# Key and value mean by eight products on the raw weights, a mean moved ahead of an expert, and low halves of weight chunks left by products

### Which function is being tuned?

```python
h = 2 * Re(sum over modes of x-coefficients * exp(dtA * t))      # tokenizer: 32 rows, 64 heads, 1024 steps
h = concatenate([broadcast(cls_tok), h], axis=1)                 # 65 tokens of 1024 for each of 32 rows
h = h + attn(layernorm(h), Wq, bq, Wk, bk, Wv, bv)               # k, v of 8 groups, q of 32 heads
h = h + ffn(layernorm(h), W, bias, A, Bf, coeffs, scales)        # x @ W.T + bias + sum of 16 low-rank experts
return h

# what the kernel makes of the weights before any token can use them
# stage = W.T + sum_e coeffs_e * scales_e * A_e.T @ Bf_e.T, less its mean over the input rows -> fh + fl
# wsum  = [Wq summed over 4 heads | Wk | Wv], less its mean over the input rows             -> wh + wl
# each as a high half (fp32r) and a low half, which is the rest
```

### Which lines change?

- The key and value mean is made of 8 products with ones on the raw weights (4 before the first `less_mean`, 4 later). GpSimd's two pair sums, which cut them to 4 products, are gone.
- `mean` and half of the key and value mean stand ahead of the third expert.
- Chunks 1 to 5 get their low halves by products; before it was chunks 3 to 5. VectorE subtracts for chunk 0, 6 and 7 only.
- The bank pairs are dealt anew (`BANKS`), and the maps of powers go through F instead of T.
- VectorE splits the class token right after the sines instead of after the last centring. GpSimd takes two of the six `part_low`, VectorE four, and GpSimd starts its two only when VectorE has finished the first group's powers.
- Chunk 4 moves behind the first group's `h_transposed`, and chunk 6 behind the first group's query and key products. In the first two groups the order of ScalarE and VectorE follows that; `h_whole` and `h_high` are `h_transposed` of ScalarE in two halves.

```diff
@@ -33,13 +33,13 @@
-BANKS = [0, 1, 2, 3, 1, 3, 2, 3]
+BANKS = [0, 1, 0, 1, 3, 0, 3, 2]
 PARTS = [("kv", 3), ("kv", 2), ("kv", 1), ("kv", 0), ("q", 0), ("q", 1)]
-BY_POOL = [0, 1, 4]
-TURNED = [3, 4, 5]
-OPEN = 3
+BY_POOL = [0, 1]
+TURNED = [1, 2, 3, 4, 5]
+OPEN = 2
 def held_by(n):
...
@@ -384,10 +382,10 @@
                         sp.dma_start(stage[:, ks, :], wt.rearrange("(a k) n -> a k n", k=K)[:, ks, :]).then_inc(wt_in[i], 16)
                     sp.dma_start(wsum[:, :, GD:], wkv.rearrange("(a k) n -> a k n", k=K)).then_inc(wkv_in, 16)
                     sp.dma_start(part[:, :, :], maps).then_inc(maps_in, 16)
+                    sp.dma_start(clst[:, :], cls.rearrange("(a k) -> a k", k=K)).then_inc(clst_in, 16)
                     for k in range(RING):
                         load_wq(k)
                     load_x(1)
-                    sp.dma_start(clst[:, :], cls.rearrange("(a k) -> a k", k=K)).then_inc(cls_in, 16)
                     sp.dma_start(cls_htok[:, :, :].rearrange("p k a -> p (k a)"), cls_row.partition_broadcast(P)).then_inc(cls_in, 16)
                     sp.dma_start(bq_raw[:, :], bq.partition_broadcast(P)).then_inc(small_in, 16)
                     for k in range(RING, K):
...
@@ -442,10 +440,6 @@
                     pool.wait_ge(const_in, 16)
                     g.tensor_copy(VB[:, :, :, G], mask_v.unsqueeze(1).to_broadcast([P, B * S, R])).then_inc(s["filled"], 1)
-                    pool.wait_ge(wkv_in, 16)
-                    for i, pair in enumerate(kv_pairs):
-                        link0(g.tensor_tensor(pair, wsum[:, 4 * i:4 * i + 2, GD:], wsum[:, 4 * i + 2:4 * i + 4, GD:], ALU.add))
-                    pool.sem_inc(kv_summed, 1)
                     sm = lambda i: small[:, i, :]
                     pool.wait_ge(z_copied, 1)
...
@@ -587,11 +581,13 @@
                     term(1)
                     pool.wait_ge(parts_copied, 2)
                     first_powers()
+                    pool.wait_ge(s["powers_ready"], 1)
                     for n in BY_POOL:
                         part_low(n)
+                    pool.wait_ge(part_lo, len(PARTS) - len(BY_POOL))
                     query_bias()
+                    scale_first(0, cls_var1, cls_rs1)
                     term(2)
-                    scale_first(0, cls_var1, cls_rs1)
                     powers_first(2)
                     powers_second(2)
                     scale_first(1)
...
@@ -732,9 +738,12 @@
                     if n < OPEN:
                         act.wait_ge(opened, 1)
                     if banks[BANKS[n]] is F:
-                        act.wait_ge(mean_lo, 1)
-                    if n == 6:
-                        act.wait_ge(centred, len(PARTS))
+                        act.wait_ge(parts_copied, 2)
+                    if n == 5:
+                        act.wait_ge(s["whole_done"], 1)
+                    if n == 7:
+                        act.wait_ge(s["htok_ready"], 1)
                     a_.activation(bank, src, ACT.Copy).then_inc(seeded, 1)
                 def high(n):
...
@@ -772,17 +781,17 @@
                 def copy_low_powers():
                     act.wait_ge(mapped, 1)
-                    a_.activation(z[:, :, :], T[:, 512:512 + 2 * H].rearrange("p (i n) -> p i n", i=2), ACT.Copy).then_inc(z_copied, 1)
-                    a_.activation(vv[:, :, :, :], T[:, 0:512].rearrange("p (i h b) -> p i h b", i=2, h=HEAD), ACT.Copy).then_inc(v_copied, 1)
+                    a_.activation(z[:, :, :], F[:, 512:512 + 2 * H].rearrange("p (i n) -> p i n", i=2), ACT.Copy).then_inc(z_copied, 1)
+                    a_.activation(vv[:, :, :, :], F[:, 0:512].rearrange("p (i h b) -> p i h b", i=2, h=HEAD), ACT.Copy).then_inc(v_copied, 1)
                 def copy_high_powers():
                     act.wait_ge(mapped, 2)
                     a_.activation(tab[:, first, T_AR:].rearrange("p h (i a) -> p i h a", i=2),
-                                  T[:, 512:1024].rearrange("p (i h a) -> p i h a", i=2, h=HEAD), ACT.Copy).then_inc(parts_copied, 1)
+                                  F[:, 512:1024].rearrange("p (i h a) -> p i h a", i=2, h=HEAD), ACT.Copy).then_inc(parts_copied, 1)
                 def copy_turned_powers():
                     act.wait_ge(mapped, 3)
-                    a_.activation(tab[:, first, T_B2:T_AR], T[:, 0:512].rearrange("p (h b) -> p h b", h=HEAD), ACT.Copy).then_inc(parts_copied, 1)
+                    a_.activation(tab[:, first, T_B2:T_AR], F[:, 0:512].rearrange("p (h b) -> p h b", h=HEAD), ACT.Copy).then_inc(parts_copied, 1)
                 def setup():
                     act.wait_ge(ones_ready, 1)
...
@@ -799,26 +808,25 @@
                                       bias=gate[:, 4 + q:5 + q]).then_inc(lora_scaled, 1)
                     seed(0)
                     seed(1)
-                    seed(2)
                     waves()
                     turns_sine()
                     mean_high()
                     sine()
-                    seed(3)
                     high(0)
                     high(1)
+                    copy_low_powers()
+                    seed(2)
+                    low_copied(1)
+                    seed(3)
+                    copy_high_powers()
+                    copy_turned_powers()
+                    seed(4)
                     high(2)
-                    seed(4)
-                    copy_low_powers()
+                    low_copied(2)
+                    part_high(0)
+                    part_high(1)
                     high(3)
                     low_copied(3)
-                    seed(5)
-                    high(4)
-                    copy_high_powers()
-                    copy_turned_powers()
-                    low_copied(4)
-                    part_high(0)
-                    part_high(1)
                     part_high(2)
                     part_high(3)
                     part_high(4)
...
@@ -840,22 +848,27 @@
                 def start():
                     setup()
+                    h_whole(1, 1)
+                    seed(5)
+                    high(4)
+                    h_high(1, 1)
+                    low_copied(4)
                     seed(6)
-                    h_transposed(1, 1)
                     high(5)
-                    high(6)
                     low_copied(5)
+                    h_by_token(1, htok[1])
                     seed(7)
-                    h_by_token(1, htok[1])
                     cls_keys()
                     cls_values()
                     cls_exponential()
+                    high(6)
                     high(7)
-                    h_transposed(2, 0)
+                    h_whole(2, 0)
                     keys(1)
+                    h_high(2, 0)
                     h_by_token(2, htok[0])
+                    exponential(1)
                     values(1)
-                    exponential(1)
                     attended_hi(1, 1)
                     keys(2)
                     values(2)
...
@@ -1095,6 +1109,10 @@
                                 m = mm(bank[:, 512 * o:512 * o + 512], neg[:, :], neg[:, 0:1].to_broadcast([N, 512]), start=True, stop=True)
                     m.then_inc(opened, 1)
+                    for _ in range(times):
+                        for o in range(2):
+                            mm(F[:, 512 * o:512 * o + 512], neg[:, :], neg[:, 0:1].to_broadcast([N, 512]), start=True, stop=True)
                 def mean():
                     pe.wait_ge(ksum_ready, 1)
                     for o in range(2):
@@ -1104,32 +1122,33 @@
                 def low_powers():
                     pe.wait_ge(maps_in, 16)
                     pe.wait_ge(base_ready, 3)
-                    pe.wait_ge(unit_lo, 1)
+                    pe.wait_ge(mean_lo, 1)
                     to_parts(3, arg[:, :, Z_V:], 0)
                     to_parts(4, arg[:, :, Z_V:], 256)
                     to_parts(1, small[:, 7, :], 512)
                     to_parts(2, small[:, 7, :], 512 + H).then_inc(mapped, 1)
-                def kv_mean():
-                    pe.wait_ge(unit_lo, 3)
-                    pe.wait_ge(kv_summed, 1)
-                    for i in range(4):
-                        m = mm(HT[:, 0:512], ones[:, :], kv_pairs[i // 2][:, i % 2, :], start=(i == 0), stop=(i == 3), skip_group_check=True)
-                    m.then_inc(mean_done, 1)
+                def kv_mean(ks):
+                    pe.wait_ge(wkv_in, 16)
+                    for k in ks:
+                        m = mm(HT[:, 0:512], ones[:, :], wsum[:, k, GD:], start=(k == 0), stop=(k == K - 1), skip_group_check=True)
+                    if K - 1 in ks:
+                        m.then_inc(mean_done, 1)
                 def high_powers():
                     pe.wait_ge(z_copied, 1)
                     to_parts(1, arg[:, :, Z_A:Z_V], 512)
                     to_parts(2, arg[:, :, Z_A:Z_V], 768).then_inc(mapped, 1)
-                def q_mean():
-                    for k in range(K):
```

(100 more changed lines are left out.)

### What did one profiled run look like?

The page is one execution under the profiler, slowest core; times in us unless marked ns, Lnnn a source line. Parts: engine busy times, 40 slices in busy tenths (PEclk is TensorE's granted clock), DMA queues, the critical chain, the costliest instruction groups (busy, mean ns, idle before and its releaser), DMA issues.

```text
span 522.1 us, 11361 instructions
## 1 busy us (share of the span) xinstructions
PE 499.4 (96%) x4599; PEld 457.9 (88%) x4599; DVE 403.3 (77%) x513; ACT 220.5 (42%) x294; POOL 250.0 (48%) x196
## 2 busy tenths in 40 slices
PE   4989889889999999999999999999999999999997
PEld 2435487879999999999999999999999999999997
DVE  6999974698878786768886776777777879796684
ACT  5356634625251646261615552525252525243520
POOL 0138960416775737386757283616171525250324
PEclk9989989999999999999999999999999999999999
DMA  8983002020303030303030302121212121212111
GB/s 341 405 312 100 11 4 49 5 41 22 72 15 78 14 79 12 83 10 83 10 81 12 69 24 63 32 62 33 62 31 62 31 55 35 51 30 49 34 41 52
DMA packets 50397, 34.68 MB, mean 66 GB/s; under 512 B 35984, under 2 KB 44560, under 8 KB 49840
## 3 DMA queue, kind: packets, MB, share of 16 engines
q1 hardware_dynamic: 50064, 33.79, 22.9%
q10 hardware_dynamic: 288, 0.26, 0.2%
HBM read 21.30 MB, written 12.75 MB: 65 GB/s over the span
## 4 chain that ended last, share of the span: by engine, by line
PE 84%; DVE 10%; DMA 2%; issue 2%; ACT 2%; DVEq 0%; SPq 0%; ACTq 0%
PE F L907 30%; PE Q L907 26%; PE T L925 6%; PE T L971 5%; PE HT L934 3%; PE F L1061 2%; PE Q L1030 1%; PE F L1007 1%; PE HT L1061 1%; DVE pm L1277 1%; PE F L1018 1%; PE T L1061 1%; PE T L1020 1%; DMA lora_a<-in_fa 1%; DVE pm L1253 1%
## 5 line engine op out<-in xcount | busy, mean ns | idle before, releaser
L907 PE MATMUL F<-fh,hh 128*128 128x256 f32 x504 | 104.3, 287 | 0.0
L907 PE MATMUL F<-fl,hh 128*128 128x256 f32 x504 | 101.6, 282 | 0.0
L907 PE MATMUL Q<-wh,hh 128*128 128x256 f32 x384 | 89.0, 297 | 0.0
L556 POOL TENSOR_TENSOR QA<-qkc,cst 128x1024 f32<-128x1024 f32 x16 | 34.8, 2173 | 103.8 <-DMA qkc<-qk_scratch 90.6
L907 PE MATMUL Q<-wl,hh 128*128 128x256 f32 x384 | 83.1, 282 | 0.0
L907 PEld LDWEIGHTS F<-fh,hh 128*128 128x128 f32 x504 | 77.7, 189 | 1.6
L907 PEld LDWEIGHTS F<-fl,hh 128*128 128x128 f32 x504 | 77.8, 189 | 0.0
L713 ACT ACTIVATE hh<-hw 128x512 fp32r<-128x512 f32 x32 | 20.2, 632 | 115.9 <-DVE hw L1375 114.5
L907 PE MATMUL F<-fh,hl 128*128 128x256 f32 x504 | 67.7, 287 | 0.0
L907 PEld LDWEIGHTS Q<-wh,hh 128*128 128x128 f32 x384 | 63.4, 189 | 1.1
L907 PEld LDWEIGHTS F<-fh,hl 128*128 128x128 f32 x504 | 63.2, 189 | 0.7
(11 more groups left out here) (250 smaller groups left out, 920.2 us busy)
## 6 DMA issues: line engine op xcount, KB each, us to landing
out_rows<-E SPq DMA_DIRECT2D x60, 128.0 KB, 2.1
stage<-in_wt SPq DMA_DIRECT2D x4, 1024.0 KB, 12.1
ring<-in_wq SPq DMA_DIRECT2D x8, 512.0 KB, 12.2
qk_scratch<-qk SPq DMA_DIRECT2D x16, 256.0 KB, 3.0
qkc<-qk_scratch SPq DMA_DIRECT2D x16, 256.0 KB, 2.6
wsum<-in_wkv SPq DMA_DIRECT2D x1, 2048.0 KB, 19.8
xc<-in_x SPq DMA_DIRECT2D x32, 64.0 KB, 2.3
lora_a<-in_fa SPq DMA_DIRECT2D x1, 1024.0 KB, 5.2
```

What stands on the lines that cost most here:

```text
L556: g.tensor_tensor(QA[:, :, :, :], qkc[:, 0, :, :].unsqueeze(2).to_broadcast([P, B, R, D]), mask_q.unsqueeze(1).unsqueeze(3).to_broadcast([ ...
L907: m = mm(dst[:, at:at + 256], take(t, k), a[:, k, cols.start + at:cols.start + at + 256], start=(n == 0 and at == 0), stop=(n == 3 * K - 1 ...
```

### How long did it take before?

| | |
|---|---|
| median of 3 executions | 521.97 us (521.87 to 522.34) |
| the profiled execution's own time, its span | 523.93 us, 522.1 us |
| mean granted TensorE clock | 0.993 |
| busy: PE, DVE, ACT, POOL | 96%, 77%, 42%, 48% of the span |
| chain that ended last | PE 84%, DVE 10%, DMA 2%, issue 2%, ACT 2% |
| PE busy in 0 to 110 us | 92.51 us |
| first 13 us slices, PE in tenths | 4 9 8 9 8 8 9, then 9 |

### What was expected?

TensorE was taken to hold the kernel behind the first 110 us, so its queue's gain there counts: 4.4 + 1 + 1.5 - 2.4 - 1.5 - 1.6 - 1.8 - 0.7 - 1 - 1.5, about -3.5, taken as -3: 519.0 us, range 516.5 to 521.3.

### What happened to the run time?

About level: a run takes 0.31% less time than it did.

| | before | after |
|---|---|---|
| median of 20 executions each | 522.21 us | 520.53 us |
| ratio, 95% interval | 1 | 0.9969 (0.9958 to 0.9980) |
| the profiled execution's own time, its span | 523.93, 522.1 us | 519.90, 518.1 us |
| TensorE's granted clock in the profiled execution | 0.993 | 0.999 |
| first product of the first group's output starts | 111.50 us | 108.62 us |

The change made the kernel 0.31% faster, 1.6 us (1.0 to 2.2). So a difference between the two traces is more than the change brought on the whole. Of their 4.0 us, 2.9 are there when the first group's output starts; the other 1.1 come behind it, in the part that the change left as it was, and no run looks into them.

A forecast was written before the change was run, and what follows sets the result against it.

The forecast's parts named there:

- The removed waits against the added work: First 110 us, TensorE's queue: 4.4 us of added products and 2.5 us of new waits against 8 us removed.
- +4.4 us of added products: TensorE's queue: four more fp32 products with ones, 3.50 us, and two with minus identity, 0.46 us a chunk, all on the path.
- the new waits for ScalarE's high halves: TensorE: a new wait of about 1.5 us for chunk 4's high half comes in.
- the new wait ahead of the mean: TensorE: a new wait of about 1 us comes ahead of the mean.
- the wait at the start: Start of the kernel: 0.7 us of TensorE's time goes.
- The first attention's waits: First attention: some 1.5 us go, as the powers and low parts come earlier.
- the three waits of 2.4, 1.8 and 1.6 us: TensorE's waits for the mean's low half, before the class token's products and before the first transposed product: all go.
- VectorE's relief: VectorE drops two subtractions and moves the class token's split; powers and low parts come some 6 to 8 us earlier.
- The mean's low half sooner: Without the pair sum beside VectorE's 3.25 us step and with the mean one expert earlier, about 2.6 us sooner.
- The clock: TensorE: less idling keeps the clock up, -1.5 us where it fell to 0.83, and about 1 us of slow clock later.
- The strongest way to the other side: About 524 us: added products paid in full, only the early 2.4 us come back; slower by over 0.2%: 0.08.
- its condition: The reordered tail leaves TensorE waiting for the parts as long as before.

The follow-up runs named there:

- only the front of the change: Kernel before with the row mean ahead of the third expert and eight key and value mean products at the old place, no pair sums: 519.97 us, ratio 0.9959.

### Why was the prediction right on the direction and range, and where its sum was off?

**The main cause.** The change is 1.6 us faster because, in most executions, TensorE's clock no longer falls to its lower level (1.2 of 2.4 GHz) behind an early wait. Before, TensorE waited 2.4 us for the low half of the row mean, and behind that wait the granted clock was 0.79 on average from 30 to 38 us, with 0.50, the lower level, from 32 to 34; in the profiled execution it was 0.79 again from 65 to 73 us. In the trace of after, four products fill the wait and the clock is 1.00 in both stretches. Over all executions the mean clock rose from 0.9952 to 0.9990, which is 2.0 us of 520: none of 42 executions of the old kernel had more than 0.997, and 15 of 20 of the new one had 0.999 or 1.00. It was shown from two sides. Three products of zeros put into the wait of the old kernel, 2.6 us of work that changes nothing, made it 1.7 us faster (520.16 us), and the gain is in the executions whose clock stayed up: 8 at 1.00 took 519.8 us, 4 at 0.996 or 0.997 took 522.6. And the changed kernel with GpSimd's pair sums back and only four products for the key and value mean, none of them in the wait, waited 4.5 us there, had a mean clock of 0.9904 and took 524.76 us.

The Trainium skill, "TensorE: Matmul & The Clock Gate", section "Part 1: The HAM clock gate", says that the engine's clock is gated to half when the engine has not been busy, and that where it changes varies between executions of one kernel. The old kernel agrees, with 0.50 from 32 to 34 us behind the wait, and with executions that differ: their clocks were 0.997 in 16 of 42, 0.996 in 9 and 0.993 in 17, with median times of 521.7, 522.6 and 523.5 us.

**The removed waits against the added work: this step missed.** The prediction set +4.4 us of added products and 2.5 us of new waits against 8 us of waits and start removed: -1.1 us without the clock. The added work was right or a little short (3.43 us for the four products; 0.47 to 0.70 for each with minus identity, forecast at 0.46). The waits, without the first load, fell only from 11.0 to 7.0 us, which leaves +0.4 to +0.8 us. The terms that were mis-sized: the new waits for ScalarE's high halves were 2.4 us, not 1.5, since ScalarE ran from 45.6 to 60 us with one gap of 0.9 us; the new wait ahead of the mean 1.4, not 1.0; and the wait at the start gave back 0.5, not 0.7. The first attention's waits fell by 1.5 us, and the three waits of 2.4, 1.8 and 1.6 us went, as forecast. So the reordered tail earned nothing that can be measured: the old kernel with only the front of the change, without the new banks, low halves and tail, took 519.97 us (its two later waits fell from 1.6 and 1.8 us to 0.8 and 0.4 all the same), and the changed kernel with two low halves given back to VectorE took 519.91 us.

**VectorE's relief: a little more than forecast, and worth little.** The prediction had the first group's powers and the low parts 6 to 8 us sooner. The powers came 8.2 us sooner (46.7 instead of 54.9 us) and VectorE's low parts 8.9 us (58.1 instead of 67.0). But the first transposed product started only 3.9 us sooner (51.0 instead of 54.9), and the class token's products 4.0 us, with one 4.1 us chunk pushed behind them: TensorE's own queue held them. The largest single part, the class token's split moved away from GpSimd, brought 1.0 us when it was moved alone.

**The mean's low half sooner: right.** It was forecast 2.6 us sooner and came 3.0 us sooner, 0.4 of it because the first load came that much earlier in this trace. The gain is 1.22 us instead of 3.25 for the step beside GpSimd's pair sum. The Trainium skill, "SBUF — State Buffer", section "Who interferes with whom", says that a VectorE operation with two inputs in SBUF contends with a GpSimd operation that reads SBUF; this case's trace agrees, with 3.25 against 1.22 us.

**The clock: named, but taken as two small terms.** The prediction gave it 2.5 us of its sum, read from one trace, which shows 3.4 us of lost cycles in two falls of 1.7. Over all executions the change gave back 2.0 us. That trace came from an execution 1.7 us above its kernel's median; 16 of 42 executions lost only 0.003, or 1.6 us, which is one such fall. The predicted -3 us became -1.6 because the clock term was a little less and the rest was nothing or a small loss instead of -1.1. So the range held because the clock term came nearly whole, while the balance of waits and work had the wrong sign.

**The strongest way to the other side,** that the added products are paid and nothing but the early wait comes back, did not come true. The two waits for VectorE and the parts, 1.6 and 1.8 us, went in the trace of after, so its condition failed. It was near the mark in one thing only: outside the clock, waits and work about cancelled. What it left out is that the early wait is worth its clock as well as its length.

**Left open.** The old kernel with only the row mean moved ahead of the third expert, two lines swapped, took 519.80 us; its wait was 0.9 us and its mean clock 0.9998. Its gain has an interval that overlaps that of the change, so it is not shown to be faster than the whole change, only not worse. Whether the change without the clock is a gain or a loss of up to 1 us is also open. Why the wait of 1.8 us at 65 us was followed by a lower clock in the old kernel's trace, but not in that with the products of zeros nor in that with only the mean moved, was not tested; and with that wait cut to 0.2 us, by the class token's split moved alone, 3 of 12 executions still had 0.993. Five of the 20 executions of the changed kernel had a clock of 0.997 and took 520.7 us, only 0.4 us more than the others; no trace shows where theirs fell.

### What carries over to other kernels?

Before pricing a wait of TensorE by its length, look at the granted clock of the stretch behind it: here a wait of 2.4 us was followed by a fall that lost 1.7 us of cycles. The cheapest cure is to move work that is already in the queue into the wait; here swapping two lines did at least as much as the whole change. And compare the clock over all executions with that of the profiled one, since a difference of 0.003 was 1.6 us here, as much as the whole change.

### What did the runs show of the hardware?

- A kernel got faster by useless work: three products of zeros, 2.6 us of TensorE's time, took the old kernel from a median of 522.47 to 520.16 us (1.7 us, 0.8 to 2.7, over all executions).
- In the old kernel's trace the clock was lost behind the wait and not in it: the granted clock was 1.00 on average from 24 to 30 us, where TensorE waited, and 0.50 from 32 to 34 us, where it was busy again.
- At this place a longer wait went with a lower clock. After 4.5 us of waiting the granted clock was 0.66 from 30 to 38 us, after 2.4 us it was 0.79, and after 0.9 us it stayed at 1.00. But the length alone does not settle it: a wait of 1.8 us at 65 us was followed by 0.79 in one trace and by 1.00 in two others.
- The median times less the lost cycles (one minus the mean clock, times 520 us) lie within 1.0 us of each other for all eight kernels (519.0 to 520.0 us), though TensorE's work in them differs by over 4 us.
- A cast of 128x8 elements on VectorE took 2.26 us beside a GpSimd subtraction and 0.17 us with no GpSimd operation beside it.
